# The second four jobs of rough cross scores in one group behind a quarter of the cross feed-forward

**Profiler page.** The page is one execution under the profiler, slowest core; times in us unless marked ns, Lnnn a source line. Parts: engine busy times, 40 slices in busy tenths (PEclk is TensorE's granted clock), DMA queues, the critical chain, the costliest instruction groups (busy, mean ns, idle before and its releaser), DMA issues.

```text
span 1292.3 us, 29950 instructions
## 1 busy us (share of the span) xinstructions
PE 1187.7 (92%) x9698; PEld 946.5 (73%) x9699; DVE 846.3 (65%) x2167; ACT 626.4 (48%) x1296; POOL 418.1 (32%) x711
## 2 busy tenths in 40 slices
PE   6397999999999999999999999999999726999998
PEld 4274778787877778787878777787877624888886
DVE  3727677687777777776877777777865585333332
ACT  2526364655647474746556464746464531222222
POOL 1410214141323323141413233231412323555554
PEclk9588999999999999999999999999999857999999
DMA  8502520403030312213030303122136501222221
GB/s 263 146 1 115 228 86 30 132 16 114 16 114 16 114 47 82 90 43 127 16 114 16 114 16 114 51 79 99 40 115 220 221 33 37 73 70 77 68 77 46
DMA packets 51769, 112.30 MB, mean 87 GB/s; under 512 B 7333, under 2 KB 38863, under 8 KB 44944
## 3 DMA queue, kind: packets, MB, share of 16 engines
q1 hardware_dynamic: 45456, 96.81, 22.3%
q0 software_dynamic: 5616, 14.43, 3.9%
q10 hardware_dynamic: 656, 0.52, 0.1%
HBM read 89.72 MB, written 22.94 MB: 87 GB/s over the span
## 4 chain that ended last, share of the span: by engine, by line
PE 77%; DVE 10%; ACT 4%; issue 4%; DMA 2%; POOL 1%; SPq 0%; DVEq 0%; ACTq 0%; POOLq 0%
PE bank L1649 69%; PE bank L1684 3%; DVE a_p L1397 2%; PE bank L1850 2%; ACT shared L874 2%; PE bank L2037 1%; DMA rows_skip<-shared 1%; DVE up_low L1189 1%; ACT a_p L869 1%; PE bank L2004 1%; DVE b_ql L1286 1%; POOL shared L994 1%; DVE a_split L1313 0%; DVE a_split L1314 0%; DVE a_split L1312 0%
## 5 line engine op out<-in xcount | busy, mean ns | idle before, releaser
L1649 PE MATMUL bank<-shared 128*128 128x256 f32 (+4 forms) x1728 | 318.9, 376 | 22.4 <-DVE shared L1576 12.2
L1649 PEld LDWEIGHTS bank<-shared 128*128 128x128 f32 (+2 forms) x1728 | 220.4, 167 | 82.4 <-issue 40.3
L1397 DVE TENSOR_TENSOR a_p<-a_p,eb 128x385 f32<-128x385 f32 x256 | 125.9, 556 | 75.6 <-ACT a_p L869 75.6
L1058 POOL TENSOR_SCALAR a_rz<-a_ms 128x2 f32<-128x2 f32 x16 | 3.1, 191 | 407.9 <-ACT a_sq L908 407.9
L869 ACT ACTIVATE a_p<-bank 128x385 f32<-128x385 f32 x256 | 105.1, 504 | 44.4 <-PE bank L1649 44.3
L1612 DVE TENSOR_TENSOR shared<-bank,shared 128x512 f32<-128x512 f32 x39 | 27.0, 692 | 93.5 <-ACT shared L943 93.5
L874 ACT ACTIVATE shared<-bank 128x512 f32<-128x512 f32 x128 | 66.2, 603 | 32.6 <-PE bank L1649 32.5
L1349 DVE TENSOR_REDUCE shared<-bank 128x2 f32<-128x512 f32 x128 | 79.5, 685 | 1.3 <-PE bank L1649 1.3
L1038 POOL TENSOR_TENSOR a_split<-a_sq,a_split 128x256 f16<-128x256 f32 x64 | 42.8, 700 | 104.9 <-ACT a_split L813 104.9
L1649 PE MATMUL bank<-down,shared 128*128 x312 | 73.7, 379 | 0.8 <-ACT shared L945 0.8
L1649 PEld LDWEIGHTS bank<-down,shared 128*128 128x128 f32 x312 | 59.1, 190 | 9.9 <-issue 1.0
(11 more groups left out here) (258 smaller groups left out, 2955.4 us busy)
## 6 DMA issues: line engine op xcount, KB each, us to landing
w_low<-low_w SPq DMA_DIRECT2D x44, 1024.0 KB, 4.8
up<-in_L_ffn_up_w SPq DMA_DIRECT2D x8, 1024.0 KB, 15.0
x_in<-in_x SPq DMA_DIRECT2D x16, 256.0 KB, 2.8
shared<-in_ctx SPq DMA_DIRECT2D x16, 256.0 KB, 3.0
rows_skip<-shared SPq DMA_DIRECT2D x16, 256.0 KB, 6.1
down<-in_L_ffn_down_w SPq DMA_DIRECT2D x8, 512.0 KB, 12.5
rows_x<-shared SPq DMA_DIRECT2D x15, 256.0 KB, 5.8
toep<-a_hT SPq DMA_DIRECT2D x1, 3072.0 KB, 10.2
```

Source lines behind the costliest of these rows:

```text
L1397: tt(a_p[:, n_ % NPA], a_p[:, n_ % NPA], eb[:, n_], ALU.mult).then_inc(sig["a_p"], 1)
L1649: return mm(out, lhsT=lhsT, rhs=rhs, start=first, stop=last, **kw)
```

**Starting point.**

| what | before |
|---|---|
| median of 3 runs | 1292.53 us |
| profiled execution | 1294.01 us, span 1292.3 us |
| PE busy | 1187.7 us, 92% of the span |
| DVE busy | 846.3 us, 65% |
| ACT busy | 626.4 us, 48% |
| chain that ended last | PE 77%, DVE 10%, ACT 4%, issue 4% |

**Computes.**

```python
x = x + self_attention(layernorm(x))             # 16 heads of 16, causal, feed-forward of 1024
x = x + cross_attention(layernorm(x), ctx_1024)  # 8 heads of 32, then a feed-forward of 1024 and two norms
x = x + experts(layernorm(x))                    # nearest of 8 centroids chooses a row's expert

# of the cross attention:
scores = jnp.einsum('bqhd,bkhd->bhqk', Q, K) * scale
attn1 = jax.nn.softmax(scores, axis=-1)
attn2 = jax.nn.softmax(scores - 1.0, axis=-1)
attn = attn1 - lam * attn2
```

**Patch.** TensorE's rough scores of jobs 4 and 5, which stood behind `B.v`, and those of jobs 6 and 7, which stood between `D.h1` and `D.h2`, become one call between `D.h1` and `D.h2`. A call of four jobs uses all four groups of 32 rows. The banks of `B.m6`, `B.m7`, `A.q0`, `A.k0`, `A.q1` and `A.k1` change with it. No instruction of another engine moves in its list.

```diff
-    out += [("B.q_", 3), ("A.v", 6), ("B.m0", 1), ("B.m1", 2), ("B.m2", 3), ("B.m3", 0), ("B.v", 7), ("B.m4", 1)]
-    out += [("B.m5", 2), ("D.h1", 4), ("B.m6", 0), ("B.m7", 1), ("D.h2", 5), ("A.q0", 3), ("A.k0", 0), ("A.q1", 1)]
-    out += [("A.k1", 2), ("D.h3", 4), ("B.max", 6)]
+    out += [("B.q_", 3), ("A.v", 6), ("B.m0", 1), ("B.m1", 2), ("B.m2", 3), ("B.m3", 0), ("B.v", 7), ("D.h1", 4)]
+    out += [("B.m4", 1), ("B.m5", 2), ("B.m6", 3), ("B.m7", 0), ("D.h2", 5), ("A.q0", 1), ("A.k0", 2), ("A.q1", 3)]
+    out += [("A.k1", 0), ("D.h3", 4), ("B.max", 6)]
...
             if Bb:
                 rows_out(it, "B.v", b_ctxT, w1v)
-                rough((4, 5))
             if Dd:
                 split_cols_out(it, "D.h1", d_qT_hi, d_qT_low, w11_hi, w11_low, 2)
             if Bb:
-                rough((6, 7))
+                rough((4, 5, 6, 7))
             if Dd:
                 split_cols_out(it, "D.h2", d_qT_hi, d_qT_low, w11_hi, w11_low, 4)
```

**Forecast.** The prediction took TensorE to bound the kernel in a steady turn. About 1.05 us lost per turn, 15 x 1.05 = 16 us in all, gave 1308 us, between 1302 and 1313, with a chance of 0.88 for slower.

**After the run.** The changed kernel took 1307.89 us, median of 4 runs (1303.45 to 1308.89), against 1293.2 us for the kernel before beside it (1291.69 to 1297.38): 14.7 us slower, a ratio of 1.01 with a 95% interval of 1.0072 to 1.0128. The profiled execution took 1303.45 us with a span of 1301.7 us. Its busy times did not grow: PE 1177.5 us (90%), 10.2 us less than before, DVE 846.3 us (65%) and ACT 626.8 us (48%). What grew is waiting.

What follows compares the result with a forecast made beforehand.

Steps and rivals of the forecast that it cites:

- TensorE gains 0.4 us ahead of the transposes: Rough products ahead of D.h2: one group fewer on TensorE, D.h2 starting near 580.55 instead of 580.97 us.
- VectorE comes 1.5 to 1.6 us later with the low parts, and TensorE waits about 1.2 us for them: VectorE's list from maximum 4 on: first low part ends near 583.3 instead of 581.7 us; TensorE is ready at 582.1.
- The new banks add about 0.25 us (2.4 us for the transposes, against 2.15 us in their row before): A's transposes: A.q1 and A.k1 take the banks of maxima 6 and 7, the latter ending near 585.1, not 583.5 us.
- About 1.05 us per turn stays lost: End of A's transposes: near 585.7 us against 584.66 before, with the work behind them following TensorE.
- The turn without A loses about as much, which makes 15 turns: Fourteen turns hold A, B and D; the one without A loses similarly waiting for maxima: 15 x 1.05 = 16 us.
- If VectorE's lag were covered, the grouping would count in full, 6.5 us: Strongest opposing case: only the saved rough group counts, 15 x 0.43 = 6.5 us, giving 1286 us; chance of faster 0.06.

**Why the prediction was right, and where its terms were off.**

The prediction, 1308 us and slower, held: 1307.89 us. That the two agree to 0.1 us is luck, as the four times lie between 1303.45 and 1308.89 us and several terms were off. The main cause is the one it named. VectorE works through its list in order. The maxima of rough jobs 4 and 5 stand in that list ahead of the low parts of A's queries, and the change puts the products for those maxima behind D.h1, 1.43 us later in the turn (3.79 us instead of 2.36 us behind its first rough scores). So VectorE idles for 1.34 us per turn with other work at hand, the low parts come late, and TensorE, which is the bound here, waits for them. With the maxima of jobs 4 and 5 moved behind the low parts, and nothing else altered, the kernel took 1288.47 us and a turn 58.78 us instead of 60.09 us; in a kernel with the new banks alone, which does not have the wait, the same move of the maxima left the turn at 58.96 us. The whole difference of 1.31 us per turn is thus the wait and what hangs on it.

The Trainium skill, PSUM — Partial Sum Buffer, Engine vs sequencer instructions, says that the queues of ScalarE, VectorE and GpSimd are strict first in, first out. The trace agrees: the low parts' inputs were ready at 580.90 us, and VectorE stood idle before 583.56 us and took them up only at 585.56 us.

Point by point, counted from the first rough scores of a turn:

- *TensorE gains 0.4 us ahead of the transposes.* It gains more, 0.63 us: the last products of D.h2 start 6.14 us into the stretch before and 5.51 us after. The forecast took off the rough group's own 0.43 us, to the start of the next product. The rest lies in the group's neighbours, as these rows of TensorE in the kernel before show:

```profile
579.96 0.40 PE L1649 MATMUL bank<-d_qT_hi,w_low 128*128 128x256 f32 x2
580.20 0.40 PE L1649 MATMUL bank<-d_qT_low,w_hi 128*128 128x256 f32 x2
...
580.96 0.51 PE L1649 MATMUL bank<-d_qT_hi,w_hi 128*128 128x256 f32 x2
581.31 0.40 PE L1649 MATMUL bank<-d_qT_hi,w_low 128*128 128x256 f32 x2
...
582.26 0.40 PE L1649 MATMUL bank<-d_qT_low,w_hi 128*128 128x256 f32 x2
...
584.47 0.49 PE L1649 MATMUL bank<-d_qT_hi,w_hi 128*128 128x256 f32 x2
```

Pairs of one form follow each other every 0.24 us, but the rough group, at 580.53, starts 0.33 us behind the pair before it, and the first pair behind it takes 0.35 us. That is 0.2 us on top of the 0.43 us. The term was mis-sized by these 0.2 us.
- *VectorE comes 1.5 to 1.6 us later with the low parts, and TensorE waits about 1.2 us for them.* Right in mechanism, and nearly in size. The low parts start 1.40 us later in the turn (6.32 us behind the first rough scores instead of 4.92 us), as the scores of job 4, too, come about 0.2 us sooner than forecast. The wait is 1.15 us idle in the row, and 1.31 us from where the transposes could have started (5.51 us and the last pair's 0.24 us) to where they did (7.06 us).
- *The new banks add about 0.25 us (2.4 us for the transposes, against 2.15 us in their row before).* The size holds against the kernel before: from their start to that of D.h3 the transposes take 2.23 us, against 1.96 us, 0.27 us more. But the 2.15 us were taken as the price of the transposes, and they already held waits for banks: with banks that are free in time the row is 1.96 us, and the start of D.h3 follows 1.77 us behind theirs. So with such banks the changed kernel took 1300.72 us, 0.5 us per turn less, twice the 0.25 us. The new banks with the rough groups in their old places took 1291.67 us: they hurt only together with the late maxima.
- *About 1.05 us per turn stays lost.* Measured: -0.63 + 1.31 + 0.27 = 0.95 us up to D.h3, and 1.00 us for the turn. The gain was taken 0.2 us too small and the wait 0.1 us too small; the two errors have opposite signs, so half of the first cancelled.
- *The turn without A loses about as much, which makes 15 turns.* This step failed. That turn does have a wait, for the last maxima, 1.95 us ahead of the transposes that take all of them (B.max, L1861), and the granted clock behind it was 0.52 for 3.3 us, the lower of its two levels (1.2 GHz), against 1.00 in the 3 us ahead of the wait. The products that follow there (`bank<-shared`, 8 columns) start 14.18 us behind the first rough scores instead of 11.33 us. But in the kernel before, VectorE waited 2.92 us for a load in that turn, and in the changed one it did not. From the first rough scores of that turn to this work of VectorE (L1464) the profiles differ by only 0.05 us, 34.52 us before and 34.57 us after. The first row is of the kernel before, the other two of the changed one:

```profile
1021.86 0.88 DVE L1464 SCALAR_TENSOR_TENSOR shared<-shared 128x256 f32<-128x256 f32 x2 [2.92 <-DMA rows_skip<-shared]
```
```profile
1005.23 0.97 PE L1861 MATMUL bank<-ident,shared 128*128 128x128 f32 x4 [1.95 <-DVE shared L1349]
...
1031.93 0.88 DVE L1464 SCALAR_TENSOR_TENSOR shared<-shared 128x256 f32<-128x256 f32 x2
```

- *If VectorE's lag were covered, the grouping would count in full, 6.5 us.* With the lag taken away the kernel took 1288.47 us, about 5 us below the kernel before. Of the 0.31 us per turn, the grouping itself is worth 0.18 us (58.96 us with the groups apart again, all else the same), and 0.13 us come from the new banks. The grouping keeps less than its 0.63 us because the maxima of all four jobs then fall late, and the transposes wait for their banks: they start 0.09 us later behind D.h2 and take 2.13 us instead of 1.77 us to the start of D.h3. The maxima moved and free banks together were not run.

From the first of the rows that open a turn to VectorE's work in the turn without A, the two profiles differ by 13.4 us: 0.4 us in the first turn, 12.0 us in twelve more and 1.0 us in the last turn with A. The profiled executions as wholes differ by only 9.4 us, as the changed one happened to be 3.3 us shorter ahead of that stretch and 0.7 us shorter behind it. The medians differ by 14.7 us. Two kernels with the same turn (58.78 and 58.79 us) had medians 1.5 us apart, so differences of that size between whole times say nothing, and what lies between 13.4 and 14.7 us has no place in the profiles.

**What to carry to other kernels.**

When work of the bounding engine moves later in its list, read the list of the engine that consumes it: what stands behind the consumer there, though it has nothing to do with the move, comes later by the same wait. A saved group on the bounding engine is worth at most what the consumer's order and the banks let through, so move the consumers along with the producers (here from 1307.89 to 1288.47 us with two numbers in VectorE's list). And a row of the profile that may hold waits is no price for the work in it: here the transposes took 2.15 us in their row and 1.96 us when their banks were free.

**What the runs showed that was not expected.**

Two separate calls of two rough jobs each, one behind the other, take the same 0.44 us as one call of four, and four products in two row groups, standing alone, take 0.43 us. The second call's products use row groups that the first leaves free, so by these times they run beside it. A group also costs about 0.2 us in its neighbours: with the one between B.v and D.h1 gone, the second pair of D.h1's products starts 2.08 us behind B.v, against 2.26 us before with the group's own 0.43 us taken off. That the change of form is the reason is argued and not shown. In the kernel before, the weights of the rough group are loaded from 580.53 us, when its products start, and those of D.h2 from 580.96 us, when they start; within D.h1 the load starts 0.11 us ahead of its products (580.09 and 580.20 us).

The Trainium skill, TensorEngine Tiling (Array Packing), Key Properties, says that tiles work independently, loads and products in parallel, and that a change of tiling mode drains TensorE. The 0.44 us for either way of calling agree with the first. The late loads and the 0.18 us fit the second, but no run here measured such a change by itself.
